# Layer 2: lower and upper 64 partitions of each pair of transfers on two DMA queues, wave stores issued by ScalarE

**Trace summary.** The page is one execution under the profiler, slowest core; times in us unless marked ns, Lnnn a source line. Parts: engine busy times, 40 slices in busy tenths (PEclk is TensorE's granted clock), DMA queues, the critical chain, the costliest instruction groups (busy, mean ns, idle before and its releaser), DMA issues. The chain is left out here.

```text
span 7442.9 us, 113640 instructions
## 1 busy us (share of the span) xinstructions
PE 6268.6 (84%) x45126; PEld 3755.2 (50%) x45126; DVE 4002.6 (54%) x6814; ACT 2397.8 (32%) x4658; POOL 548.4 (7%) x941
## 2 busy tenths in 40 slices
PE   0889999999999857999988899989898988899533
PEld 0677788788788623455443454443454443444100
DVE  6678788788766613464144654144663154663222
ACT  0434444344344313543233322233332234332000
POOL 0000000000000010000110011100001100001100
PEclk9999999999999878999999899989899989899655
DMA  7989899899888594004956578955569955666788
GB/s 278 241 251 264 228 273 274 228 271 269 221 178 183 120 215 101 20 22 105 265 141 175 121 189 218 264 146 149 143 174 237 267 135 131 164 163 178 203 227 213
DMA packets 325341, 1421.67 MB, mean 191 GB/s; under 512 B 36308, under 2 KB 37108, under 8 KB 259188
## 3 DMA queue, kind: packets, MB, share of 16 engines
q1 hardware_dynamic: 222976, 960.31, 53.2%
q0 software_dynamic: 101056, 453.04, 19.2%
q10 hardware_dynamic: 820, 1.33, 0.0%
HBM read 911.23 MB, written 503.32 MB: 190 GB/s over the span
## 5 line engine op out<-in xcount | busy, mean ns | idle before, releaser
L435 PE MATMUL ps_y<-w_proj,x_tiles 64*128 64x192 f32 x12288 | 1141.7, 333 | 34.9 <-ACT x_tiles L505 32.0
L1200 PE MATMUL ps<-branches,w_conv 48*64 48x512 f32 x3072 | 551.0, 796 | 580.7 <-DMA branches<-r 402.8
L435 PEld LDWEIGHTS ps_y<-w_proj,x_tiles 64*128 64x128 f32 x12288 | 1016.3, 191 | 37.2 <-issue 37.0
L1543 DVE TENSOR_TENSOR x_out<-ps,x_out 128x1024 f32<-128x1024 f32 x384 | 469.6, 1223 | 865.1 <-PE ps L1200 864.9
L460 PEld LDWEIGHTS ps_o<-basis,z_basis 64*128 64x128 f32 x12288 | 743.4, 191 | 317.0 <-issue 314.8
L516 ACT ACTIVATE y_px<-ps_y 128x768 f32<-128x768 f32 x512 | 415.3, 811 | 1296.8 <-PE ps_y L435 1296.8
L460 PE MATMUL ps_o<-basis,z_basis 64*128 64x64 f32 x12288 | 814.9, 280 | 3.3 <-DVE x_rows L556 2.4
L505 ACT ACTIVATE x_tiles<-x_rows,minus_mean 128x256 f32<-128x256 f32 x1536 | 662.4, 497 | 29.6 <-DMA x_rows<-x 29.6
L546 DVE TENSOR_TENSOR z_basis<-ps_z,gain 128x768 f32<-128x768 f32 x512 | 486.6, 950 | 319.5 <-PE ps_z L447 294.1
L556 DVE TENSOR_TENSOR x_rows<-ps_o,x_rows 128x768 f32<-128x768 f32 x512 | 488.7, 955 | 169.3 <-PE ps_o L460 169.2
L1114 PE MATMUL ps<-plane,w_conv 64*64 64x512 f32 x3072 | 404.8, 662 | 180.1 <-DMA plane<-x 179.7
(11 more groups left out here) (155 smaller groups left out, 7256.3 us busy)
## 6 DMA issues: line engine op xcount, KB each, us to landing
x_rows<-x SPq DMA_DIRECT2D x128, 1536.0 KB, 17.4
x<-x_rows SPq DMA_DIRECT2D x128, 1536.0 KB, 16.1
plane<-x SPq DMA_DIRECT2D x256, 768.0 KB, 10.9
x_out<-x SPq DMA_DIRECT2D x256, 768.0 KB, 8.9
out<-x_out POOLq DMA_DIRECT2D x256, 768.0 KB, 8.4
stat_ring<-x POOLq DMA_DIRECT2D x96, 1536.0 KB, 13.9
stat_ring<-x SPq DMA_DIRECT2D x32, 1536.0 KB, 6.9
branches<-r SPq DMA_DIRECT2D x256, 192.0 KB, 9.4
```

What stands on the lines that cost most here:

```text
L435: ins = nc.tensor.matmul(y_ps[:, i, t * C:(t + 1) * C], xr[rows, slot, h, t * P:(t + 1) * P], k.w_proj[rows, n, h, :], start=(h == 0), sto ...
L1200: ins = mm(out_ps[b * 64:(b + 1) * 64, half, :], k.w2[rows, h, :], br[rows, slot, b, :], start=True, stop=True)
L1543: v.tensor_tensor(part, out_ps, part, ALU.add).then_inc(o_summed, 1)
```

**Timings so far.**

- median of 3 runs: 7419.31 us (7409.56 to 7421.67)
- profiled execution: 7444.72 us, span 7442.9 us
- busy: TensorE, VectorE, ScalarE, GpSimd: 84%, 54%, 32%, 7% of the span
- HBM read, written: 911.23 MB, 503.32 MB
- queue q1 (SyncE): 960.31 MB, 53.2% of 16 DMA engines' span
- queue q0 (GpSimd): 453.04 MB, 19.2%
- output stripes load / store, from issue to landing: 8.9 us / 8.4 us, 768 KB each

**Computes.**

```python
x1 = _c1x1(x, conv1_w)                              # 192 -> 48 channels
x_0, x_05, x_1 = (x1[:, :C0], x1[:, C0:C1 - C0], x1[:, C1 - C0:C1])   # 16 each
Fre = _frft2d(x_05.astype(C64), angle)
mag, pha = (jnp.abs(Fre), jnp.angle(Fre))
mag_out = _c1x1(_c3x3(mag * mask1, mag_s_w, mag_s_b) * mask1 + _c1x1(mag * mask2, mag_f_w, mag_f_b) * mask2, mag_w, mag_b)
pha_out = _c1x1(pha, pha_w, pha_b)
ifrft = jnp.abs(_frft2d(jax.lax.complex(mag_out * jnp.cos(pha_out), mag_out * jnp.sin(pha_out)), -angle))
fre = jnp.fft.rfft2(x_1)
mo = _c1x1(jnp.abs(fre), conv_1_w, conv_1_b)
po = _c1x1(jnp.angle(fre), conv_1_w, conv_1_b)
x_1o = jnp.fft.irfft2(jax.lax.complex(mo * jnp.cos(po), mo * jnp.sin(po)), s=(H, W))
x_0o = _c1x1(x_0, conv_0_w, conv_0_b)
return _c1x1(jnp.concatenate([x_0o, ifrft, x_1o], axis=1), conv2_w)   # 48 -> 192
```

**Patch.** The lower 64 partitions of every pair of transfers (x1 of the rounds, x1 and branches of the output, the output itself) stay with or go to SyncE. The upper 64 go to ScalarE for x1 of the rounds and to GpSimd for the output, loads and stores, with semaphores of their own (`upper_in`, `upper_out`). SyncE and GpSimd each run the output as one loop: store of stripe s-2, then load of stripe s. The wave stores leave GpSimd and are issued by ScalarE right behind the copy that makes the wave.

```diff
@@ -933,6 +933,7 @@
         x_in, v_f_in, v_r_in = ([sem(f"{s}{i}") for i in range(2)] for s in ("x_in", "v_f_in", "v_r_in"))
         r0_out, f_out, r_out, w_out = ([sem(f"{s}{i}") for i in range(2)] for s in ("r0_out", "f_out", "r_out", "w_out"))
         o_in, o_out = ([sem(f"{s}{i}") for i in range(2)] for s in ("o_in", "o_out"))
+        upper_in, upper_out = ([sem(f"{s}{i}") for i in range(2)] for s in ("upper_in", "upper_out"))
         conv_made, s_moved, tr_made, tr_moved = (sem(s) for s in ("conv_made", "s_moved", "tr_made", "tr_moved"))
         if_made, if_squared, if_added, if_rooted = (sem(s) for s in ("if_made", "if_squared", "if_added", "if_rooted"))
         ir_made, ir_moved = sem("ir_made"), sem("ir_moved")
@@ -958,6 +959,12 @@
             if value > 0:
                 eng.wait_ge(semaphore, value)
+        def branches_stored(eng, m):
+            for b in range(2):
+                eng.wait_ge(r0_out[b], (m + 1) * (ROUNDS // 2 * 32))
+                eng.wait_ge(f_out[b], (m + 1) * (C0 // 2 * 16))
+                eng.wait_ge(r_out[b], (m + 1) * (C0 // 2 * 16))
+
         with nc.Block() as block:
             @block.sync
@@ -972,10 +979,7 @@
                     if i < 2:
                         need(sp, made, n * N_MIX)
                     need(sp, conv_made, n * ROUNDS + i - 1)
-                    for half in range(2):
-                        stripe = (i // 2) * 4 + half * 2 + i % 2
-                        sp.dma_start(xt[half * PC:(half + 1) * PC, i % 2, :, :],
-                                     x1v[n, stripe]).then_inc(x_in[i % 2], 16)
+                    sp.dma_start(xt[0:PC, i % 2, :, :], x1v[n, (i // 2) * 4 + i % 2]).then_inc(x_in[i % 2], 16)
                 def load_waves(m, c):
@@ -992,16 +996,15 @@
                 def load_out(m, s):
                     slot, turn = s % 2, m * (STRIPES // 2) + s // 2
-                    need(sp, o_out[slot], turn * 32)
-                    for b in range(2):
-                        sp.dma_start(x_out[b * 64:(b + 1) * 64, slot], out_v("x1")[m, s, b]).then_inc(o_in[slot], 16)
+                    need(sp, o_out[slot], turn * 16)
+                    sp.dma_start(x_out[0:64, slot], out_v("x1")[m, s, 0]).then_inc(o_in[slot], 16)
                     if s == 0:
-                        for b in range(2):
-                            sp.wait_ge(r0_out[b], (m + 1) * (ROUNDS // 2 * 32))
-                            sp.wait_ge(f_out[b], (m + 1) * (C0 // 2 * 16))
-                            sp.wait_ge(r_out[b], (m + 1) * (C0 // 2 * 16))
-                    for half in range(2):
-                        sp.dma_start(br[half * 64:half * 64 + C1, slot], rv[m, s, half]).then_inc(o_in[slot], 16)
+                        branches_stored(sp, m)
+                    sp.dma_start(br[0:C1, slot], rv[m, s, 0]).then_inc(o_in[slot], 16)
+
+                def store_out(m, s):
+                    sp.wait_ge(o_summed, m * N_OUT + s * PARTS + PARTS)
+                    sp.dma_start(out_v("out")[m, s, 0], x_out[0:64, s % 2]).then_inc(o_out[s % 2], 16)
                 for n in range(NB + 1):
                     for i in range(2):
@@ -1016,8 +1019,13 @@
                         if n > 0 and i % 2 and i // 2 + 2 < C0:
                             load_waves(n - 1, i // 2 + 2)
                     if n > 0:
-                        for s in range(STRIPES):
-                            load_out(n - 1, s)
+                        for s in range(STRIPES + 2):
+                            if s >= 2:
+                                store_out(n - 1, s - 2)
+                            if s < STRIPES:
+                                load_out(n - 1, s)
+                for slot in range(2):
+                    sp.wait_ge(o_out[slot], NB * (STRIPES // 2) * 16)
             @block.gpsimd
             def _(pool):
@@ -1038,31 +1046,18 @@
                     pool.wait_ge(ir_moved, m * 32 + 2 * c + 2)
                     pool.dma_start(r_rows[m, 2 * C0 + c], o_r[:, c % 2, :, :]).then_inc(r_out[c % 2], 16)
-                def store_wave(n, i):
-
-                    pool.wait_ge(rowed, n * N_MIX + i + 1)
-                    row, done = out_sb[:, i % 2, :], w_out[i % 2]
-                    if i >= F0:
-                        pool.dma_start(w_f[n, (i - F0) * P:(i - F0 + 1) * P, :], row).then_inc(done, 16)
-                    elif i == 0:
-                        pool.dma_start(w_r[n, 0:P, 0:SIDE], row[:, 0:SIDE]).then_inc(done, 16)
-                        pool.dma_start(w_r[n, C0:P, SIDE:2 * SIDE], row[C0:P, SIDE:2 * SIDE]).then_inc(done, 16)
-                    elif i < N_R - 1:
-                        pool.dma_start(w_r[n, i * P:(i + 1) * P, :], row).then_inc(done, 16)
-                    else:
-                        pool.dma_start(w_r[n, 0:C0, SIDE:2 * SIDE], row[P - C0:P, 0:SIDE]).then_inc(done, 16)
+                def load_out(m, s):
+
+                    slot, turn = s % 2, m * (STRIPES // 2) + s // 2
+                    need(pool, upper_out[slot], turn * 16)
+                    pool.dma_start(x_out[64:P, slot], out_v("x1")[m, s, 1]).then_inc(upper_in[slot], 16)
+                    if s == 0:
+                        branches_stored(pool, m)
+                    pool.dma_start(br[64:64 + C1, slot], rv[m, s, 1]).then_inc(upper_in[slot], 16)
                 def store_out(m, s):
-                    slot = s % 2
                     pool.wait_ge(o_summed, m * N_OUT + s * PARTS + PARTS)
-                    for b in range(2):
-                        pool.dma_start(out_v("out")[m, s, b], x_out[b * 64:(b + 1) * 64, slot]).then_inc(o_out[slot], 16)
-
-                def outs(n, point):
-                    if n > 0:
-                        for u in range(*POINTS[point]):
-                            if u % PARTS == PARTS - 1:
-                                store_out(n - 1, u // PARTS)
+                    pool.dma_start(out_v("out")[m, s, 1], x_out[64:P, s % 2]).then_inc(upper_out[s % 2], 16)
                 for n in range(NB + 1):
                     for i in range(ROUNDS):
@@ -1071,30 +1066,14 @@
                         if n > 0 and i % 2:
                             store_f(n - 1, i // 2)
                             store_r(n - 1, i // 2)
-                    if n == NB:
-                        for s in range(STRIPES):
-                            store_out(n - 1, s)
-                        continue
-                    for i in range(*F_GROUPS[0]):
-                        outs(n, ("F", i))
-                    for g, (first, last) in enumerate(M_GROUPS):
-                        for i in range(first, last):
-                            if i == last - 1 and g != R_DONE and g + 1 < len(F_GROUPS):
-                                for j in range(*F_GROUPS[g + 1]):
-                                    outs(n, ("F", j))
-                            outs(n, ("mid", i))
-                            if i >= 2 and i not in (F0, F0 + 1):
-                                store_wave(n, i - 2)
-                            outs(n, ("end", i))
-                        if g == R_DONE:
-                            for i in (N_R - 2, N_R - 1):
-                                store_wave(n, i)
-                            for j in range(*F_GROUPS[g + 1]):
-                                outs(n, ("F", j))
-                    for i in (N_MIX - 2, N_MIX - 1):
-                        store_wave(n, i)
+                    if n > 0:
+                        for s in range(STRIPES + 2):
+                            if s >= 2:
+                                store_out(n - 1, s - 2)
+                            if s < STRIPES:
+                                load_out(n - 1, s)
                 for slot in range(2):
-                    pool.wait_ge(o_out[slot], NB * (STRIPES // 2) * 32)
+                    pool.wait_ge(upper_out[slot], NB * (STRIPES // 2) * 16)
             @block.tensor
             def _(pe):
@@ -1190,7 +1169,8 @@
                     s, h = u // PARTS, u % PARTS
                     slot = s % 2
                     if h == 0:
-                        pe.wait_ge(o_in[slot], (m * (STRIPES // 2) + s // 2 + 1) * 64)
+                        pe.wait_ge(o_in[slot], (m * (STRIPES // 2) + s // 2 + 1) * 32)
+                        pe.wait_ge(upper_in[slot], (m * (STRIPES // 2) + s // 2 + 1) * 32)
                     need(pe, o_summed, m * N_OUT + u)
                     if u == 0:
                         pe.wait_ge(ir_moved, (m + 1) * 32)
@@ -1304,8 +1284,18 @@
                 a = nc.scalar.activation
                 act.wait_ge(cleared, 1)
+                def load_x1(n, i):
+
+                    if i < 2:
+                        need(act, made, n * N_MIX)
+                    need(act, conv_made, n * ROUNDS + i - 1)
+                    act.dma_start(xt[PC:2 * PC, i % 2, :, :],
+                                  x1v[n, (i // 2) * 4 + 2 + i % 2]).then_inc(x_in[i % 2], 16)
+
                 def move_conv1(n, i):
```

(24 more changed lines are left out.)

**Estimate beforehand.** The prediction took TensorE's waits for transfers to bind in the tail, and DMA to be at or near its limit in the rounds. Its terms, 25 + 30 + 15 - 10, made 60 us less: 7360 us, range 7255 to 7445.

**Outcome.** Faster: a run takes 2.4% less time than it did.

The changed kernel took 7239.35 us (median; 7231.12 to 7244.32) against 7415.88 us: ratio 0.9758, 95% interval 0.9742 to 0.9774, 177 us less. The prediction had 60 us less and a range down to 7255.

What follows compares the result with a forecast made beforehand.

Steps and rivals of the forecast that it cites:

- Two issues one after the other cost 0.6 us, and that is what the change saves: Tail after the last image: issuing both halves at once saves about 0.9 us for each stripe, counted as 25 us.
- DMA is the limit in the rounds, so 15 of 62.6 us go: Rounds loading stripes: DMA at or near its limit (share 1.03, 262 GB/s), so 15 of 62.6 us of waits go.
- Stores of outputs queue behind GpSimd's waves, 30 us in the mixing: Outputs during the mixing: stores no longer queue behind GpSimd's waves, 30 us less of 181 us of waits.
- 10 us lost at two changes of image: Changes of image: SyncE loads the next image's lower halves only after the last output store, 10 us lost in sum.
- A store behind a load in the same queue makes it slower: Strongest way to lose: 2 us more per tail stripe and full stalls at image change, about 7450 us; slower 0.20.

**Why the prediction was right in direction and far too small.**

**The main cause.** The gain of 177 us comes from moving the lower and the upper 64 partitions at the same time. Before, one queue moved one half and then the other. For loads of x1 this was shown directly: the rounds of the three later images took 881 us with the halves one after the other on one queue and 826 with one half on each of two queues; with one queue and six small transfers that alternate between the halves they took 825, and with two queues that both work on the same half 878 (each of these two measured once). So it is the partitions that receive together, not the number of queues.

The Trainium skill, "SBUF — State Buffer", section "Door 1: The DMA port swizzle", says that DMA bandwidth depends on how many of the 16 ports of SBUF the partitions reach, and that partitions 0 to 63 and 64 to 127 lie on different ones. By that rule one half alone has half of the ports, and the trace agrees in direction: in the rounds the same 61 MB kept the engines busy for 248 to 253 us with one half at a time and for 223 to 225 with both. No run here counts ports, so this part of the mechanism stays the page's.

For the output it is shown that the halves of one transfer must be on two queues: with whole stripes given to two queues in turn, each queue moving one half after the other, the tail went back from 474 to 517 us, its time before the change, and with the upper half issued 0.85 us behind the lower (0.27 in the changed kernel) it stayed at 479. Turns within one queue were not tried there, so that it is the partitions for the output too is carried over from x1, not shown, and the engines' time does not say so. Stretches of the tail before, after, and with the changed kernel's reload of either half waiting for the stores of both (the last two numbers are the DMA share and GB/s):

```profile
6926.00:7427.00 501.00, 190.84 (x770) 29.32 (x768) 117.69 (x98) 0.82 (x3) 40.49 (x64) 0.50 0.85 221
```

```profile
6768.00:7230.00 462.00, 189.87 (x769) 30.17 (x768) 116.98 (x97) 0.54 (x2) 59.52 (x97) 0.51 0.95 241
```

```profile
6746.00:7206.00 460.00, 190.40 (x769) 30.18 (x768) 117.05 (x97) 0.62 (x2) 59.73 (x97) 0.50 0.83 242
```

In the changed kernel the rate rose by 9% and the share by 12%: a byte took no less of the engines' time than before, they only stood still less. With the reload waiting for both stores they stood still about as long as before, and a byte took 11% less of their time. The tail was 474 and 471 us; why two so different ways come out alike stays open.

**"Two issues one after the other cost 0.6 us, and that is what the change saves": failed.** This was the step on which 25 us of the tail stood: the prediction had the halves no longer one after the other, but put a price on their issue alone. The tail gained 43 us, and for another reason: with GpSimd's three issues for each stripe put off by about 0.6 us, the way from a stripe's last sum to its slot's next branches was 18.9 us, against 18.7 in the changed kernel and 21.4 before. The same rule stands in the Trainium skill, "DMA: Bandwidth & Descriptors", section "Rules for kernel authors": spreading transfers over issuing engines only saves time of issue, and two transfers to disjoint halves of the partitions aren't worth it, since they share the engines. For x1 the runs agree that more queues alone do not help (878 us against 881). They do not agree that disjoint halves gain nothing, and the runs decide: halves at once were worth 2.4% of the kernel, time of issue little of it.

**"DMA is the limit in the rounds, so 15 of 62.6 us go": mis-sized.** The step read a DMA share of 1.03 as a ceiling on bytes. The share counts the time that packets take, and packets got shorter when both halves moved: at the same share of 1.03 the rounds went from 262 to 287 GB/s. The term was 55 us; waits for x1 alone fell by 42. That it was not a matter of wave loads standing ahead of x1 is shown too: with x1 alone on ScalarE's queue, both halves one after the other, the rounds stayed at 887 us.

**"Stores of outputs queue behind GpSimd's waves, 30 us in the mixing": failed, and the gain there was 81.** With only the wave stores moved to ScalarE, the kernel took 7416 us against 7420 (ratio 0.9999, interval 0.9987 to 1.0012). The trace of the kernel before could have told: from the last sum of a stripe to the issue of its second store it took a median of 0.93 us in the mixing, with waves in GpSimd's program, and 0.92 in the tail, without any. What the mixing gained was a slot that is ready sooner. From the last sum to the next branches it took 22.1 us on average before and 20.0 after, and about half of the stripes in the mixing start as soon as their branches land. The mixing follows this way from kernel to kernel: 22.1 us and 2414 before; 21.9 and 2394 with the output divided by stripe; 20.7 and 2351 with the upper half issued late; 20.0 and 2334 in the changed kernel; 19.3 and 2302 with the reload waiting for both stores. Dividing the output by stripe, which keeps the waves on ScalarE but moves the halves one after the other, gave back some 60 of the 81 us. So the two larger of the three gains that the prediction added up, 25 and 30 us, stood on causes worth little here; that their direction came out right is luck.

**"10 us lost at two changes of image": held.** TensorE waits 5.5 us there for x1 of the third image and 5.9 for the fourth.

**"A store behind a load in the same queue makes it slower": did not happen.** In the tail a half's store landed 8.4 us after its issue before the change (median), and 6.4 (lower) and 8.2 (upper) after it; the DMA share rose from 0.86 to 0.98 and its rate from 225 to 248 GB/s.

Loads and stores both took part: with the stores of the output split and its loads left on one queue, the tail took 501 us (517 before, 474 with both) and the mixing 2360 (2414 and 2334). How much falls to each is rough, as the reload waited for both stores in that run.

**What to carry to other kernels.**

A busy DMA share says that packets are under way, not that the engines can move no more: see whether only half of the partitions are being read or written, and if so let the other half move at the same time, on a second queue or, as tried here for loads alone, in small turns on the same one. Where a slot must be stored and loaded again before the next work can start, that whole way is the price to look at, and a few us of it come back at every use. And before a gain is put down to a queue of instructions, measure in the trace how long the instruction waited there.

**What was not expected of the hardware.**

Rounds of the first image gained nothing from halves on two queues, 244 and 242 us, but 20 us from halves in turns on one queue (223, measured once; kernels with the same loads as the changed one took 236 to 245). Stretches of the kernel before and of the one in turns:

```profile
2636.00:2880.00 244.00, 156.86 (x1025) 62.44 (x1026) 32.61 (x128) 35.72 (x32) 32.05 (x64) 0.82 0.94 216
```

```profile
2623.00:2846.00 223.00, 151.77 (x1024) 60.91 (x1024) 32.32 (x128) 35.68 (x32) 32.07 (x64) 0.85 0.91 237
```

In the changed kernel the two queues did not keep step there; its issues of x1, in KB and median us to landing:

```profile
plane<-x SPq DMA_DIRECT2D x30, 768.0 KB, 7.1
...
plane<-x ACTq DMA_DIRECT2D x30, 768.0 KB, 11.2
```

Both halves count on one semaphore, and this view gives the earlier landings to the queue that issues first; the packets of the two queues bear it out. The first packet of SyncE's half started 1.7 us after its issue and that of ScalarE's 4.7 us (medians), issued 0.06 us apart, and the last of ScalarE's ended 3.5 us after the last of SyncE's. So much of each pair still moved alone; why ScalarE's queue came last stays open. That halves in step do better fits the run in which the reload of either half waits for both stores: 32 us less in the mixing than the changed kernel (2302 against 2334), though all that run adds is a wait.
